# Two transformer layers: layer 0's norms interleaved with its first projections, projection pieces and weight sums in halves

**Profiler page.** How to read it: one execution, slowest core, us unless ns; L and a number is a source line. 1 busy time by engine, 2 the same in 40 slices (tenths; PEclk the granted TensorE clock), 3 DMA queues, 4 the chain that set the end, 5 groups by cost and what they waited for, 6 DMA issues and landing times. The chain is left out here.

```text
span 2359.9 us, 34886 instructions; the slowest of 8 cores (2347.9 to 2359.9 us)
## 1 busy us (share of the span) xinstructions
PE 1980.6 (84%) x12314; PEld 921.0 (39%) x12314; DVE 1165.7 (49%) x2056; ACT 1095.4 (46%) x1986; POOL 28.8 (1%) x72
## 2 busy tenths in 40 slices
PE   3688887888879999599998888877795499979999
PEld 2433333332334444244444444443442244434444
DVE  3222444433444542241463666666655688876442
ACT  3465555565431110011222777776743778874221
POOL 0000000000000000000000000000000000000000
PEclk9799878877889999799999899888797599989999
DMA  8001333440018850664001000000202122223332
GB/s 213 2 1 37 108 125 126 143 99 1 1 42 218 231 169 1 134 178 70 3 1 25 13 11 11 10 11 2 37 2 73 72 63 79 74 85 112 107 107 89
DMA packets 60071, 170.09 MB, mean 72 GB/s; under 512 B 3840, under 2 KB 36608, under 8 KB 48896
## 3 DMA queue, kind: packets, MB, share of 16 engines
q1 hardware_dynamic: 53536, 134.31, 16.9%
q0 software_dynamic: 6368, 33.56, 8.7%
HBM read 167.85 MB, written 33.55 MB: 85 GB/s over the span
## 5 line engine op out<-in xcount | busy, mean ns | idle before, releaser
L653 PE MATMUL f0R<-lnT,wgu 128*128 128x512 bf16 x1536 | 337.4, 383 | 27.9 <-DMA wgu<-f0wgu_d 27.9
L419 ACT ACTIVATE a0bq<-a0S 128x1024 bf16<-128x1024 f32 (+1 forms) x320 | 266.5, 894 | 191.2 <-PE a0S L344 190.6
L653 PEld LDWEIGHTS f0R<-lnT,wgu 128*128 128x128 bf16 x1536 | 151.7, 99 | 213.3 <-issue 35.7
L688 ACT ACTIVATE f0si<-f0R 128x1024 bf16<-128x1024 f32 x48 | 49.1, 1023 | 389.2 <-PE f0R L653 389.2
L1287 PE MATMUL g1hp<-g1q1T,g1t 128*128 128x512 bf16 x1024 | 225.0, 381 | 5.5 <-DVE g1a L1407 4.2
L1311 PE MATMUL g1hp<-g1t,g1q1T 128*128 128x512 fp8e4 x1024 | 222.9, 381 | 1.8 <-ACT g1q1T L1362 1.8
L361 PE MATMUL a0y<-a0bq,a0vv 128*64 128x512 bf16 (+3 forms) x640 | 131.5, 406 | 50.9 <-ACT a0bq L419 20.2
L714 DVE TENSOR_TENSOR f0hT<-f0si,f0R 128x1024 bf16<-128x1024 bf16 x48 | 58.6, 1222 | 227.9 <-PE f0R L653 227.9
L1084 ACT ACTIVATE a1pt<-a1T 128x768 bf16<-128x768 bf16 (+2 forms) x152 | 118.5, 785 | 113.0 <-PE a1T L969 102.8
L1287 PEld LDWEIGHTS g1hp<-g1q1T,g1t 128*128 128x128 fp8e4 x1024 | 98.4, 98 | 131.9 <-issue 19.2
L1311 PEld LDWEIGHTS g1hp<-g1t,g1q1T 128*128 128x128 bf16 x1024 | 100.5, 98 | 123.9 <-issue 4.2
(11 more groups left out here) (189 smaller groups left out, 2934.6 us busy)
## 6 DMA issues: line engine op xcount, KB each, us to landing
a0wst<-g1w_d SPq DMA_DIRECT2D x32, 1024.0 KB, 4.8
f0wst<-g1w_d SPq DMA_DIRECT2D x32, 1024.0 KB, 6.0
hs_scr<-g1hsp SPq DMA_DIRECT2D x32, 512.0 KB, 3.2
g1q1T<-hs_scr SPq DMA_DIRECT2D x8, 2048.0 KB, 10.5
wgu<-f0wgu_d POOLq DMA_DIRECT2D x24, 512.0 KB, 6.9
xs<-x SPq DMA_DIRECT2D x4, 2048.0 KB, 26.0
t_scr<-f0wt SPq DMA_DIRECT2D x32, 256.0 KB, 2.5
g1t<-t_scr SPq DMA_DIRECT2D x2, 4096.0 KB, 15.1
```

The lines of the kernel that those rows point to most:

```text
L419: s.activation(bq[:, u % 4, :, n0:512], sS[:, u % 2, :, n0:512], AF.Square).then_inc(s_sq, 1)
L653: mm = t.matmul(R[:, k % 4, 512 * n2:512 * (n2 + 1)], wgu[:, cc % 3, x, j, :], lnT[:, j, t0 + 512 * n2:t0 + 512 * (n2 + 1)], start=(j == 0 ...
```

**Starting point.**

- time, median of 3: 2360.39 us (2360.01 to 2364.5)
- the profiled execution: its time; span of the slowest core (core 4): 2361.38 us; 2359.9 us
- busy: PE, DVE, ACT: 1980.6 (84%), 1165.7 (49%), 1095.4 (46%) us
- granted TensorE clock, core 4, whole span: 0.898
- granted clock, 40 to 60, 60 to 80, 80 to 100 us: 0.76, 0.67, 0.72
- granted clock, 112 to 180, 180 to 250, 250 to 525 us: 0.90, 0.90, 0.84
- PE busy in 250 to 525 us: 223.13 us

**Computes.**

```python
# layer 0; layer 1 is a block-sparse attention and a ternary-weight FFN with a depthwise conv
x = x + _L0_attn_ref(_layernorm(x, axis=-1), Wq, Wk, Wv, Wo)
x = x + _L0_ffn_ref(_layernorm(x, axis=-1), w_gate, w_up, w_down)

def _L0_attn_ref(hidden_states, Wq, Wk, Wv, Wo):     # 16 heads, q and k of 16, v of 64
    q, k, v = (projections of hidden_states)
    qf, kf = taylor_exp(q), taylor_exp(k)            # [1, x/d^(1/4), x x^T/(sqrt(2d))]
    A = jnp.tril(jnp.einsum('bhnf,bhmf->bhnm', qf, kf))
    y = jnp.einsum('bhnm,bhme->bhne', A, v)
    z = 1.0 / (jnp.einsum('bhlf,bhlf->bhl', qf, jnp.cumsum(kf, axis=2)) + EPS)
    y = y * z[..., None]
    return y.transpose(0, 2, 1, 3).reshape(b, l, N_HEADS * V_DIM) @ Wo

# layer 1's FFN needs the mean of |w| of w1 and w2
def weight_quant(w):
    scale = 1.0 / jnp.clip(jnp.mean(jnp.abs(w)), 1e-05)
    return jnp.clip(jnp.round(w * scale), -1, 1) / scale
```

**Patch.** In the front, the norm of tile t becomes an item `L` of its own, and tiles 4 to 15 are put between projection pieces. Statistics and the Ln and Exp of the variance go by two tiles instead of four; x is loaded in eight transfers instead of four, with group 0's weights behind the first two. Each piece becomes two half items: half 1 goes on where half 0 stopped and then signals. Among the 40 batches of a group 13 get no half, 20 get one, and the seven where a chunk ends get two. Weight sums are 64 of 1024 columns (four buffers) instead of 32 of 2048 (two buffers), one at each half item on VectorE.

```diff
--- before.py
+++ after.py
@@ -142,6 +142,8 @@
 
 
 A0_PIECES = 17
+A0_ENDS = (1, 5, 11, 19, 21, 25, 31)
+A0_NONE = (0, 4, 10, 18, 20, 24, 30, 2, 12, 22, 32, 38, 39)
 
 
 def a0_order():
@@ -157,9 +159,12 @@
             for b in range(0, len(js), 2):
                 batches.append((p, c, [len(units) + x for x in range(2)], b + 2 == len(js)))
                 units += [(p, c, js[b]), (p, c, js[b + 1])]
-    out = [("P", 0, i) for i in range(A0_PIECES)]
+    out = [("L", ti) for ti in range(4)]
+    for i in range(A0_PIECES):
+        out += [("P", 0, i, 0), ("P", 0, i, 1)]
+        if i < 12 and i % 4 > 0:
+            out += [("L", ti) for ti in range(i + 3, i + 4 + i % 4 // 3)]
     out += [("S", u) for u in batches[0][2]]
-    done = {g: A0_PIECES if g == 0 else 0 for g in range(5)}
     ready = []
 
     def finish(ti):
@@ -177,10 +182,10 @@
         if last:
             out.append(("E", 4 * p + c))
         if g < 3:
-            due = ((k % 40 + 1) * A0_PIECES + 39) // 40
-            while done[g + 1] < due:
-                out.append(("P", g + 1, done[g + 1]))
-                done[g + 1] += 1
+            if k % 40 == 0:
+                halves = [("P", g + 1, i, x) for i in range(A0_PIECES) for x in range(2)]
+            for _ in range(0 if k % 40 in A0_NONE else 2 if k % 40 in A0_ENDS else 1):
+                out.append(halves.pop(0))
         if p == 7:
             if last:
                 ready += range(4 * c, 4 * c + 4)
@@ -193,7 +198,7 @@
 
 def emit_l0attn(nc, p, xs, ident, x_in, w0_d, wo_d, qb_d, w_d, acc, lnT_next, wgu, wgu_d, w_gu):
     units, order = a0_order()
-    users = [it for it in order if it[0] in "PWQ"]
+    users = [it for it in order if it[0] in "WQ" or it[0] == "P" and it[3] == 0]
     bank = {it: n for n, it in enumerate(users)}
     turn = {it: sum(x[0] == it[0] for x in users[:n]) for n, it in enumerate(users)}
     diag = {u: n for n, u in enumerate(u for u, (_, c, j) in enumerate(units) if j >= 4 * c)}
@@ -210,7 +215,7 @@
         lnT = place(nc, p + "lnT", 0, [128, ND, T], BF16)
         wo = place(nc, p + "wo", 0, [128, ND, D], BF16)
         w0 = place(nc, p + "w0", 32, [128, 4, ND, 512], BF16)
-        wst = place(nc, p + "wst", 32, [128, 2, 2048], F32)
+        wst = place(nc, p + "wst", 32, [128, 4, 1024], F32)
         yT = place(nc, p + "yT", 64, [128, ND, T], BF16)
         vv = place(nc, p + "vv", 96, [128, 2, NT, 256], BF16)
         qT = place(nc, p + "qT", 112, [128, 2, T], BF16)
@@ -235,14 +240,14 @@
 
         N1, N2 = norm_state(nc, es, p + "n1"), norm_state(nc, es, p + "n2")
         cst, cstd, s_nb = sem("cst"), sem("cstd"), sem("nb")
-        l_x = [sem(f"x{g}") for g in range(4)]
+        l_x = [sem(f"x{g}") for g in range(8)]
         wq = [sem(f"w{g}") for g in range(4)]
         s_wo = sem("wo")
         s_pj, s_pe = sem("pj"), sem("pe")
         s_S, s_sq, s_mk, s_av = sem("sS"), sem("sq"), sem("mk"), sem("av")
         s_ch, s_ln, s_z, s_y = sem("ch"), sem("ln"), sem("z"), sem("yv")
         s_wp, s_we = sem("wp"), sem("we")
-        l_w, s_ws = [sem(f"lw{i}") for i in range(2)], sem("ws")
+        l_w, s_ws = [sem(f"lw{i}") for i in range(4)], sem("ws")
 
         def bank_free(t, n):
             if n >= 2:
@@ -252,7 +257,6 @@
         with nc.Block() as blk:
             @blk.gpsimd
             def _(g):
-                g.dma_start(w0[:, 0, :, :], w0_d[0, :, :, :]).then_inc(wq[0], 16)
                 g.memset(eps[:, :], 2e-12)
                 g.memset(N1.rstd[:, NT:NT + 1], LN_EPS)
                 g.memset(N2.rstd[:, NT:NT + 1], LN_EPS)
@@ -271,7 +275,9 @@
                 g.affine_select(step[:, :], step[:, :], [[1, NT]], ALU.is_ge, 0.0,
                                 base=-1, channel_multiplier=-1)
                 g.drain().then_inc(cst, 1)
-                g.wait_ge(l_x[3], 16)
+                g.wait_ge(l_x[1], 16)
+                g.dma_start(w0[:, 0, :, :], w0_d[0, :, :, :]).then_inc(wq[0], 16)
+                g.wait_ge(l_x[7], 16)
                 for q in range(1, 4):
                     g.dma_start(w0[:, q, :, :], w0_d[q, :, :, :]).then_inc(wq[q], 16)
                 g.wait_ge(s_pj, A0_PIECES * 4)
@@ -281,56 +287,61 @@
 
             @blk.sync
             def _(sp):
-                for g in range(4):
-                    sp.dma_start(xs[:, 4 * g:4 * g + 4, :],
-                                 x_in[512 * g:512 * (g + 1), :].rearrange("(n pp) m -> pp n m", pp=128)
+                for g in range(8):
+                    if g == 2:
+                        sp.wait_ge(wq[0], 16)
+                    sp.dma_start(xs[:, 2 * g:2 * g + 2, :],
+                                 x_in[256 * g:256 * (g + 1), :].rearrange("(n pp) m -> pp n m", pp=128)
                                  ).then_inc(l_x[g], 16)
                 sp.dma_start(qb[:, :], qb_d).then_inc(cstd, 16)
                 sp.wait_ge(s_pj, A0_PIECES * 2)
-                for i in range(32):
-                    if i >= 2:
-                        sp.wait_ge(s_ws, i - 1)
-                    sp.dma_start(wst[:, i % 2, :],
-                                 w_d[i // 16][:, 2048 * (i % 16):2048 * (i % 16 + 1)]).then_inc(l_w[i % 2], 16)
+                for i in range(64):
+                    if i >= 4:
+                        sp.wait_ge(s_ws, i - 3)
+                    sp.dma_start(wst[:, i % 4, :],
+                                 w_d[i // 32][:, 1024 * (i % 32):1024 * (i % 32 + 1)]).then_inc(l_w[i % 4], 16)
 
             @blk.tensor
             def _(t):
                 t.wait_ge(cst, 1)
                 for it in order:
-                    if it[0] == "P":
-                        _, g, i = it
-                        n = bank[it]
+                    if it[0] == "L":
+                        ti = it[1]
+                        if ti >= 2:
+                            t.wait_ge(N1.ev, ti - 1)
+                        norm_pe_transpose(t, N1, lsc, ident, as_tiles(sS[:, ti % 2, 0, :]), ti)
+                    elif it[0] == "P":
+                        _, g, i, x = it
+                        n = bank[("P", g, i, 0)]
                         if g == 0 and i == 0:
                             t.wait_ge(wq[0], 16)
                         if g == 0 and i in (0, 4, 8, 12):
-                            for ti in range(i, i + 4):
-                                if ti >= 2:
-                                    t.wait_ge(N1.ev, ti - 1)
-                                norm_pe_transpose(t, N1, lsc, ident, as_tiles(sS[:, ti % 2, 0, :]), ti)
                             t.wait_ge(N1.ev, i + 4)
                         if g > 0 and i == 0:
                             t.wait_ge(wq[g], 16)
-                        bank_free(t, n)
+                        if x == 0:
+                            bank_free(t, n)
                         if i == 16:
-                            t.wait_ge(s_pe, n)
-                            for tt in range(NT):
+                            if x == 0:
+                                t.wait_ge(s_pe, n)
+                            for tt in range(8 * x, 8 * x + 8):
                                 mm = t.matmul(pj[0:16, n % 2, 0:256], ew[:, 15 - tt:31 - tt],
                                               vv[:, g % 2, tt, :], start=(tt == 0), stop=(tt == NT - 1))
                         elif i % 4 < 2:
                             c0 = 128 * (i % 4)
-                            for j in range(ND):
+                            for j in range(4 * x, 4 * x + 4):
                                 mm = t.matmul(pj[:, n % 2, :], w0[:, g, j, c0:c0 + 128],
                                               lnT[:, j, 512 * (i // 4):512 * (i // 4 + 1)],
                                               start=(j == 0), stop=(j == ND - 1))
                         else:
-                            for r in range(2):
-                                tt = 4 * (i // 4) + 2 * (i % 4 - 2) + r
-                                for j in range(ND):
-                                    mm = t.matmul(pj[:, n % 2, 256 * r:256 * (r + 1)],
-                                                  lnT[:, j, 128 * tt:128 * (tt + 1)],
-                                                  w0[:, g, j, 256:512],
-                                                  start=(j == 0), stop=(j == ND - 1))
-                        mm.then_inc(s_pj, 1)
+                            tt = 4 * (i // 4) + 2 * (i % 4 - 2) + x
+                            for j in range(ND):
+                                mm = t.matmul(pj[:, n % 2, 256 * x:256 * (x + 1)],
+                                              lnT[:, j, 128 * tt:128 * (tt + 1)],
+                                              w0[:, g, j, 256:512],
+                                              start=(j == 0), stop=(j == ND - 1))
+                        if x == 1:
+                            mm.then_inc(s_pj, 1)
                     elif it[0] == "S":
                         u = it[1]
                         pr, c, j = units[u]
@@ -397,18 +408,19 @@
```

(73 more changed lines are left out.)

**Predicted.** The prediction took TensorE as layer 0 attention's main engine, idling for ScalarE and VectorE. It took 20 us (front) and 18 us (units) from 2360.4 us, giving 2322 us, range 2302 to 2344 us.

**Outcome.** Change in run time: -2.8%.

The changed kernel takes 2294.7 us (median of 4 runs, 2289.02 to 2299.32) against 2361.32 us before: a ratio of 0.9715, 95% interval 0.969 to 0.974, so 67 us less. The forecast was 2322 us, with 2302 to 2344 us as its range: the direction was right, and the gain was larger than the range allowed. The profiled execution's slowest core (core 5) spans 2291.8 us against 2359.9 us.

What follows compares the result with a forecast made beforehand.

Steps and rivals of the forecast that it cites:

- The front should give 20 us: Layer 0's norms and first projections: fewer gaps, an earlier start and a higher clock save 20 us.
- tiles are needed later than they land, so I charge nothing: Front: the DMA order puts x pieces behind the first weights; no cost was charged for it.
- Some 13 of the gaps between tiles should go: Front: ScalarE normalizes beside projections; of 17.6 us between later tiles plus 5.4 us before projections, some 13 us go.
- 3 us were forecast: Front's start: two tiles' statistics instead of four ahead of the first normalization save about 3 us.
- The front's granted clock, from which 4 us were forecast: Front: TensorE's own work, 60.1 us at a clock near 0.72, gains perhaps 4 us from fewer gaps.
- The units should give 18 us: Attention units: spread half pieces and halved weight sums remove a third of TensorE's 53.8 us of waits, 18 us.
- the sums' hold on masks: Attention units: halved weight sums block the mask for 1.1 us rather than 2.3 us; no separate gain given.
- The way to the other side: VectorE's in-order waits delay masks; units' clock falls 0.84 to 0.80, costing about 20 us; 2368 us; chance of slower 0.06.

**Why the gain was larger than predicted.**

The forecast gave the front (norms and group 0's projections, up to the first unit) 20 us and the units 18 us. Measured from trace to trace, the front cost 9 us and the units gave 73 us. So two terms failed: the front's, which counted on an overlap that did not come and put the new order of loads at nothing, and the units', which was four times too small.

The main cause of the 67 us is the pieces' size and place in the units: with the pieces whole and at their old batches, and all else as changed, the kernel took 2346 to 2349 us (ratio to before 0.994), against 2294.7 us with them in halves and placed. The pieces of the next group's projection are TensorE's filler between the jobs of a chunk (512 queries), where it must wait for ScalarE's squares, VectorE's masks and, at a chunk's end, Ln, Exp and a multiply. What TensorE did in the three stretches of 40 batches that have pieces in them (us, sums of the three; the waits are by what ended them, the remainder of the idle time is small and has other causes):

| kernel | length | busy | idle | for ScalarE's squares | for VectorE's masks | for the multiply at a chunk's end |
|---|---|---|---|---|---|---|
| before | 394.0 | 323.1 | 70.9 | 40.3 | 15.3 | 11.1 |
| pieces whole, old batches; sums halved | 371.6 | 311.9 | 59.7 | 40.0 | 3.8 | 10.9 |
| pieces in halves, spread evenly; sums halved | 329.5 | 286.1 | 43.4 | 7.1 | 0.4 | 35.0 |
| after the change | 318.9 | 294.5 | 24.4 | 4.3 | 6.2 | 12.9 |

(The third row is one batch short.) Halved sums took waits for masks away and left those for squares; halved pieces took the waits for squares; two halves at the chunk ends took the wait for the multiply, which halves alone had made longer. With the idle time the busy time of the same matmuls fell too, as the granted clock rose. What whole pieces did is seen at one chunk end of the kernel before. First TensorE (start, length, instruction, idle time before it):

```profile
128.24 0.38 PE L376 MATMUL a0d<-a0step,a0c 16*64 16x512 bf16 x2
128.73 0.39 PE L344 MATMUL a0S<-a0qT,a0kT 32*128 32x512 bf16 x2
129.65 0.39 PE L344 MATMUL a0S<-a0qT,a0kT 32*128 32x512 bf16 x2 [0.53 <-ACT a0bq L419]
131.74 0.41 PE L361 MATMUL a0y<-a0bq,a0vv 128*64 128x512 bf16 x2 [1.70 <-ACT a0bq L419]
131.95 0.41 PE L365 MATMUL a0d<-a0bq,a0ones 128*64 128x512 bf16 x2
132.17 0.62 PE L361 MATMUL a0y<-a0bq,a0vv 128*64 128x512 bf16 x2
132.52 0.69 PE L365 MATMUL a0d<-a0bq,a0ones 128*64 128x512 bf16 x2
```

Then ScalarE in the same microseconds:

```profile
127.56 1.94 ACT L419 ACTIVATE a0bq<-a0S 128x1024 bf16<-128x1024 f32 x2 [2.67 <-PE a0S L344]
129.39 0.69 ACT L426 ACTIVATE a0zz<-a0d,a0eps 128x512 f32<-128x512 f32 x1
130.17 0.63 ACT L428 ACTIVATE a0zz<-a0zz 128x512 f32<-128x512 f32 x1
130.71 1.92 ACT L419 ACTIVATE a0bq<-a0S 128x1024 bf16<-128x1024 f32 x2
```

ScalarE had stood 2.67 us behind a whole piece, then had two squares, Ln and Exp to do in a row, while TensorE had no filler: it waited 1.70 us, and soon behind that its matmuls ran at the lower of the clock's two levels, 1.2 GHz (0.62 and 0.69 us for what had taken 0.41 us). After the change the same place reads:

```profile
134.85 1.04 PE L333 MATMUL a0pj<-a0lnT,a0w 128*128 128x512 bf16 x4
135.73 1.04 PE L339 MATMUL a0pj<-a0w,a0lnT 128*128 128x256 bf16 x8
136.70 0.60 PE L355 MATMUL a0S<-a0qT,a0kT 32*128 32x512 bf16 x4
137.93 0.41 PE L372 MATMUL a0y<-a0bq,a0vv 128*64 128x512 bf16 x2 [0.63 <-DVE a0yT L511]
138.14 0.41 PE L376 MATMUL a0d<-a0bq,a0ones 128*64 128x512 bf16 x2
```

The filler stands where ScalarE is behind, the wait is 0.63 us, and the clock stays up.

Point by point:

- **The front should give 20 us; it cost 9 us.** Two steps failed. The first: "tiles are needed later than they land, so I charge nothing" for the new order of loads. It looked at tiles and not at what is queued behind them: a 0.5 KB bias vector, issued behind eight x transfers of which six wait for the first weights, held VectorE's first copy until 45.28 us. With that vector moved ahead of x, the front ended at 103.2 us instead of 115.9 us, and the kernel took 2281 to 2283 us. Before the change the vector came last as well, 21.9 us after its issue at 14.95 us, but VectorE's first copy came only at 39.78 us, so it cost nothing. The Trainium skill's page "DMA: Bandwidth & Descriptors" (Queues, rings and completion order) says that each DMA engine consumes the descriptors of a ring in ring order. The trace agrees: issued last, at 26.54 us, the vector landed 18.6 us later, beside the last x transfer (GpSimd's wait for that one ended at 45.48 us); issued first, it landed after 2.4 us. The step was wrong of tiles too, though for less: with the vector ahead, VectorE still stood 10.88 us for x's third transfer, and TensorE 5.79 us for the tile behind it, where at the same place of later chunks it stood about 2.5 us.
- **"Some 13 of the gaps between tiles should go"; none went.** This second step counted on ScalarE normalizing beside the projections. With the vector out of the way TensorE's waits for normalized tiles were 41.4 us, of which 15.6 us precede the first transpose: 25.8 us between tiles, against 17.6 us before. VectorE works in order, and the next pair's bias `nb` comes behind the copy of a piece that TensorE must first finish; at one such place ScalarE stood 7.33 us for it. The start did come 11.9 us earlier (first transpose at 16.5 us, not 28.4 us; 3 us were forecast), but later chunks took 19 to 22 us each, against 19 to 20 us before, and the first one more. The front's granted clock, from which 4 us were forecast, stayed at 0.78 from the first transpose to the front's end. So with the front of before put back, and the units as changed, the kernel was as good: 2283 and 2286 us.
- **The units should give 18 us; they gave 73 us** (464.3 to 390.9 us; the three stretches with pieces gave 75.1 us, and the last stretch lost 1.7 us). That half pieces and halved sums cut TensorE's waits was right, and the size of the term was wrong, three times. First, the waits were taken from rows of one matmul shape each (53.8 us); all idle time of the same 413 us was 75.0 us, and 70.9 us of the three stretches. Second, not a third of it went but two thirds (46.5 us). Third, the clock: the prediction let it rise in the front and gave the units nothing, while there the busy time fell by 28.6 us with the clock rising to 0.92 from 0.83 and 0.86 in the second and third stretch. The Trainium skill's page "TensorE: Matmul & The Clock Gate" (Loop structure matters more than you think) says that back-to-back matmuls keep the array at full clock and that a long DMA wait between them loses it. These waits are short ones, for other engines, and the rows above show the lower level behind one all the same: 0.62 and 0.69 us for 0.41 us soon behind a wait of 1.70 us.
- **How the 73 us divide**, from the units' times of one kernel after another: halved weight sums beside whole pieces 22.1 us (464.3 to 442.2), the whole pieces moved to chunk ends and every second batch 34.2 us (to 408.0), the halving 17.1 us (to 390.9). The order matters, as causes overlap: halving first and evenly gives 38.4 us, and the chunk ends then 12.9 us; halved sums are worth 22 us beside whole pieces and 6 us beside half ones. The prediction named the sums' hold on masks, and it is real (with whole sums beside half pieces that wait was 7.5 us in the third stretch, and 3.4 us with halved ones), but it gave it no share of its own.
- **The way to the other side** that the forecast named was that VectorE, working in order, would wait and hold up masks and chunk ends, and that the units' clock would fall to 0.80. Half of it occurred: VectorE's order spoilt the front, and in the units the clock rose.
- **Still open:** why evenly spread halves had the higher clock in the second and third stretch (0.98, not 0.92) though TensorE idled more (15.2 us in the second, not 8.9 us). The traces show one place where they part: behind a wait of 1.86 us at the same chunk's end, matmuls ran at the lower level from 222 to 231 us in the changed kernel, though TensorE was busy for all of the last 5 us of it, and only from 234 to 238 us with halves spread evenly. No run tells why. What follows the first product of the FFN took 3.7 us less (1649.4 us, not 1653.1 us); the other kernels, with the same code there, lay between 1649.2 and 1656.1 us, so nothing is read from it.

**What to carry to other kernels.**

Filler work for the bounding engine is worth most in small parts, set where the helper engine falls behind (here Ln and Exp at a chunk's end). For the forecast, sum all idle time of the stretch, every shape, and price the clock behind each wait as well. When loads are put in a new order, follow every small transfer behind them on the same queue to its first reader, and follow an in-order engine's list item by item before you count on an overlap.

**What the hardware showed that I had not expected.**

- GpSimd's constants, which TensorE, ScalarE and VectorE wait for at the start, were ready at about 18 us before and at 2.6 us after. Before, GpSimd issued the weight transfer first; nine memsets ran right behind it, but the next one, behind a drain, began after 14.3 us of idle time. With that transfer issued later there was no such wait, and with the old front put back it was there again (13.9 us). Why it stood isn't shown.
- The first two tiles' statistics began at 9.83 us instead of 18.82 us, with 1 MB in x's first transfer instead of 2 MB, no weights beside it, and the constants ready. The constants alone can hold them: with the old front put back, they began at 17.80 us, and what ended that wait by the profile was GpSimd, not x.
- A granted clock is not a plain function of idle time: 0.98 with 15.2 us idle in 109.6 us, and 0.92 with 8.9 us idle in 108.9 us.
